# A fourth group gathered in the second experts' phase, and a new order at the heads of phases

### Which function is being tuned?

```python
x = x + _L0_xattn_ref(ctx_2048, _layernorm(x), ...)   # 8 heads of 16, context 256 wide
x = x + _L0_ffn_ref(_layernorm(x), ...)               # top 1 of 8 experts, 512 hidden, gelu
x = x + _L1_xattn_ref(_layernorm(x), ctx_2048, ...)   # 16 heads of 64, null key and value, norm of the output
x = x + _L1_ffn_ref(_layernorm(x), ...)               # top 2 of 8, 176 hidden, and a shared expert of 352
x = x + _L2_xattn_ref(_layernorm(x), ctx_2048, ...)   # rmsnorm, projection, patches spread over the tokens
x = x + _L2_ffn_ref(_layernorm(x), ...)               # top 2 of 8, 256 hidden, silu gate
x = x + _L3_xattn_ref(_layernorm(x), ctx_2048, ...)   # 16 heads of 8 over context and own keys
x = x + _L3_ffn_ref(_layernorm(x), ...)               # top 1 of 8, 256 hidden, relu
```

### Which lines change?

`gathered_here` goes from 3 to 4 for the second experts (l1f), so that l2d gathers four groups in place of five. In l2d VectorE takes the logits of group g-2 behind the arrival of group g+2 and the row scales, no longer ahead of them. In l1a and l3a the first gathers go two tiles deep before the first rstd, and the depth grows with the steps; in l1a the keys of tile 0 are projected ahead of everything else, and GpSimd clears `zeros` behind the first gathers. The four first slot loads behind l0a, l2d and l3a are split between SyncE's and ScalarE's queues. In l0f the patch statistics are taken a tile at each step, where they were taken four tiles at a time. Not shown: the bookkeeping of semaphores, and l3a's GpSimd program, which changes as l1a's.

```diff
-def load_slots(core, sp, k):
+def load_slots(core, queue, k, engine=None):
...
-    row = core.nc.sync.value_load(core.slot_rows[0:1, k:k + 1], min_val=0, max_val=NE * REGION - P)
-    sp.dma_start(core.xs[:, s % core.slot_bufs, t, :], core.table[bass.ds(row, P), :])\
+    row = (engine or core.nc.sync).value_load(core.slot_rows[0:1, k:k + 1], min_val=0, max_val=NE * REGION - P)
+    queue.dma_start(core.xs[:, s % core.slot_bufs, t, :], core.table[bass.ds(row, P), :])\
...
-            dispatch.first_slots(sp)
+            dispatch.first_slots(sp, range(GT // 2))
...
+            dispatch.first_slots(act_eng, range(GT // 2, GT), nc.scalar)
...
 class Arrivals:
+    GATHERED_AHEAD = 2
...
+    def gather_up_to(self, pool, i):
+        while self.asked < min(i, TILES):
+            self.gather(pool, self.asked)
+            self.asked += 1
+
+    def first_gathers(self, pool, tiles):
+
+        self.gather_up_to(pool, self.GATHERED_AHEAD)
+        for i in range(tiles):
+            self.rstd_out(pool, i)
+            self.gather_up_to(pool, i + self.GATHERED_AHEAD + 1)
+
+    def next_gathers(self, pool, i, step):
+
+        self.gather_up_to(pool, i + min(self.GATHERED_AHEAD + 1 + max(0, step), Y_BUFS + 1))
...
-                if patches and i % GT == 2 and i // GT < GROUPS:
-                    patches.take_in(dve, i // GT)
+                if patches and 2 <= i < 2 + TILES:
+                    patches.take_in(dve, i - 2)
...
             for s, v in loaded:
                 pe.wait_ge(s, v)
+            project_k(0, 0)
+            project_k(0, 1)
...
-            for i in range(Y_BUFS):
-                arrivals.gather(pool, i)
-            for i in range(AHEAD1 - 3):
-                arrivals.rstd_out(pool, i)
-                arrivals.gather(pool, i + Y_BUFS)
+            arrivals.first_gathers(pool, AHEAD1 - 3)
+            nc.gpsimd.memset(zeros[:, :], 0.0).then_inc(core.zeros_ready, 1)
             for j in range(-3, TILES + 2):
...
-                if tile(j + AHEAD1 + Y_BUFS):
-                    arrivals.gather(pool, j + AHEAD1 + Y_BUFS)
+                arrivals.next_gathers(pool, j + AHEAD1, j)
...
-                if g >= 2:
-                    dispatch.logits_out(dve, g - 2)
                 if first_here <= g + 2 < GROUPS:
                     arrive(g + 2)
                 if 1 <= g <= GROUPS:
                     row_scale(g - 1)
+                if g >= 2:
+                    dispatch.logits_out(dve, g - 2)
...
-L1_FFN = Experts("l1f", 176, ACT.Silu, top=2, gated=True, shared=352, front=3, gathered_here=3)
+L1_FFN = Experts("l1f", 176, ACT.Silu, top=2, gated=True, shared=352, front=3, gathered_here=4)
```

More of the change, by code:

```diff
@@ L398, in owners, with first_slots @@
             .then_inc(self.done["owners"], 1)
-    def first_slots(self, sp):
+    def first_slots(self, queue, tiles=range(GT), engine=None):
         core = self.core
-        sp.wait_ge(self.done["owners"], self.at["owners"] + 1)
+        queue.wait_ge(self.done["owners"], self.at["owners"] + 1)
         for b in range(ROW_BUFS):
-            sp.wait_ge(core.scattered[b], core.scattered_before[b])
-        for t in range(GT):
-            load_slots(core, sp, t)
+            queue.wait_ge(core.scattered[b], core.scattered_before[b])
+        for t in tiles:
+            load_slots(core, queue, t, engine)
     FIRST_LATE, LAST_WINDOW = TILES - 1, TILES + 4
@@ L502, in __init__ @@
         self.steps = 1 if cfg is None else cfg.top + 1
+        self.asked = 0
         if cfg is None:
@@ L1712, in turning_fills @@
                   ("keys", j + 2, 0), ("keys", j + 2, 1), ("query", j + 2, 0), ("query", j + 2, 1), ("x", j + 3, 0)]
-    fills = [fill for fill in fills if 0 <= fill[1] < TILES]
+    first = [("keys", 0, 0), ("keys", 0, 1)]
+    fills = first + [fill for fill in fills if 0 <= fill[1] < TILES and fill not in first]
     return {fill: n for n, fill in enumerate(fills)}
@@ L1904, in _ @@
                     project_v(j + 1, 1)
-                if tile(j + 2):
+                if tile(j + 2) and j + 2 > 0:
                     project_k(j + 2, 0)
                     project_k(j + 2, 1)
+                if tile(j + 2):
                     project_q(j + 2, 0)
@@ L1960, in _ @@
             act_eng.wait_ge(done["cleared"], at["cleared"] + 1)
+            kt_out(0, 0)
+            kt_out(0, 1)
             for j in range(-3, TILES + 1):
@@ L1981, in _ @@
         def _(pool):
-            nc.gpsimd.memset(zeros[:, :], 0.0).then_inc(core.zeros_ready, 1)
             G = nc.gpsimd
@@ L2200, in load, with take_in @@
             .then_inc(self.core.ctx_in[g % 2], 16)
[L2202 to L2212, removed]
+    def take_in(self, dve, i):
+        V, g, t = self.core.nc.vector, i // GT, i % GT
+        b = g % 2
+        if t == 0:
+            dve.wait_ge(self.core.ctx_in[b], (g // 2 + 1) * 16)
+            dve.wait_ge(self.done["patched"], self.at["patched"] + g - 1)
+        V.bn_stats(self.stats[:, b, t, :], self.ctx[:, b, t, :]).then_inc(self.done["ctx_stats"], 1)
+        dve.wait_ge(self.done["ctx_stats"], self.at["ctx_stats"] + i + 1)
+        ins = V.bn_aggr(self.mv[:, b, t, :], self.stats[:, b, t, :])
+        if t == GT - 1:
+            ins.then_inc(self.done["ctx_measured"], 1)
     def make(self, pool, g):
@@ L2250, in ends_phase @@
         values = self.core.depool_signals.values
-        values["ctx_stats"] += GROUPS
+        values["ctx_stats"] += TILES
         values["ctx_measured"] += GROUPS
@@ L2825, in _ @@
             updated = done["updated"], at["updated"]
[L2826 to L2830, removed]
+            arrivals.first_gathers(pool, AHEAD3 - 4)
             pool.wait_ge(core.slots_cleared, (NE + LAST_CLEAR) * 16)
@@ L2834, in _ @@
                     arrivals.rstd_out(pool, j + AHEAD3)
-                if tile(j + AHEAD3 + Y_BUFS):
-                    arrivals.gather(pool, j + AHEAD3 + Y_BUFS)
+                arrivals.next_gathers(pool, j + AHEAD3, j)
                 if tile(j - 1):
```

### What does the profiler show before the change?

The page is one execution under the profiler, slowest core; times in us unless marked ns, Lnnn a source line. Parts: engine busy times, 40 slices in busy tenths (PEclk is TensorE's granted clock), DMA queues, the critical chain, the costliest instruction groups (busy, mean ns, idle before and its releaser), DMA issues. The chain is left out here.

```text
span 1628.2 us, 47951 instructions
## 1 busy us (share of the span) xinstructions
PE 1361.6 (84%) x16834; PEld 1136.8 (70%) x16834; DVE 1070.1 (66%) x3211; ACT 754.0 (46%) x2053; POOL 668.9 (41%) x917
## 2 busy tenths in 40 slices
PE   5999589699999999999669995650995699999666
PEld 4878389677777877877549964540995477777566
DVE  5888566266767677667547746661654799898544
ACT  3655254344444344444216635320442588888333
POOL 2465536512322442432540055765002554743526
PEclk9999699899999999999789998755998799999779
DMA  9950144254434410000013315211332211211142
GB/s 336 379 185 16 34 118 122 68 202 178 170 137 166 191 56 14 23 25 2 22 43 94 111 53 176 68 48 47 89 93 71 89 41 38 63 36 36 48 123 70
DMA packets 130777, 157.96 MB, mean 97 GB/s; under 512 B 24543, under 2 KB 114658, under 8 KB 125040
## 3 DMA queue, kind: packets, MB, share of 16 engines
q1 hardware_dynamic: 114928, 126.23, 23.1%
q0 software_dynamic: 13024, 27.46, 5.5%
q10 hardware_dynamic: 2592, 1.20, 0.3%
HBM read 70.64 MB, written 84.63 MB: 95 GB/s over the span
## 5 line engine op out<-in xcount | busy, mean ns | idle before, releaser
L252 POOL DMA_INDIRECT slots<-carried,dest x160 | 156.7, 979 | 61.0 <-issue 44.8
L1848 PEld LDWEIGHTS l1a_t_ps<-l1a_ctx,s_l1a_w_k 128*128 128x128 f32 x1024 | 118.3, 194 | 25.2 <-issue 25.2
L1848 PE MATMUL l1a_t_ps<-l1a_ctx,s_l1a_w_k 128*128 128x128 f32 x1024 | 124.3, 280 | 0.0
L517 POOL DMA_INDIRECT l3a_y_back<-answers,back x64 | 64.2, 1003 | 135.6 <-DMA answers<-y_sb 119.6
L1838 PE MATMUL l1a_vo_ps<-s_l1a_w_v,l1a_ctx 128*64 128x512 f32 x512 | 116.9, 598 | 0.0
L1947 ACT ACTIVATE l1a_kt<-l1a_t_ps,s_l1a_null_k 128x512 f32<-128x512 f32 x64 | 44.0, 687 | 129.2 <-PE l1a_t_ps L1848 129.2
L2782 ACT ACTIVATE l3a_probs<-l3a_s_ps,l3a_least 128x128 f32<-128x128 f32 x384 | 102.3, 406 | 1.9 <-DVE l3a_least L2856 1.9
L242 POOL TENSOR_SCALAR carried<-carried,mean_var,rstd 128x128 f32<-128x128 f32 x96 | 84.0, 882 | 5.2
L2674 PEld LDWEIGHTS l3a_t_ps<-ident,l3a_probs 128*128 128x128 f32 x512 | 60.8, 149 | 35.7 <-issue 21.0
L2775 ACT ACTIVATE l3a_pt<-l3a_t_ps 128x512 f32<-128x512 f32 x128 | 71.2, 607 | 27.7 <-PE l3a_t_ps L2674 26.9
L2856 DVE TENSOR_REDUCE l3a_least<-l3a_s_ps 128x8 f32<-128x1024 f32 x64 | 74.7, 1210 | 8.3 <-PE l3a_s_ps L2687 8.2
(11 more groups left out here) (468 smaller groups left out, 3818.2 us busy)
## 6 DMA issues: line engine op xcount, KB each, us to landing
last_slots<-l1a_zeros SPq DMA_DIRECT2D x33, 1064.0 KB
slots<-l0a_zeros SPq DMA_DIRECT2D x8, 2112.0 KB
xs<-slots SPq DMA_DIRECT2D x181, 64.0 KB, 1.9
answers<-y_sb SPq DMA_DIRECT2D x43, 256.0 KB, 2.4
xs<-last_slots SPq DMA_DIRECT2D x39, 133.0 KB, 2.2
l0a_ctx<-in_ctx_t SPq DMA_DIRECT2D x32, 128.0 KB, 6.0
l0f_patch_ctx<-in_ctx_tok SPq DMA_DIRECT2D x8, 512.0 KB, 4.6
l1a_ctx<-in_ctx_t SPq DMA_DIRECT2D x32, 128.0 KB
```

What stands on the lines that cost most here:

```text
L252: core.nc.gpsimd.indirect_dma_start(core.table[:, :], bass.IndirectOffsetOnAxis(ap=core.dest[:, k, i:i + 1], axis=0), self.sent_rows[:, i, ...
L517: core.nc.gpsimd.indirect_dma_start(self.y_back[:, i % Y_BUFS, k, :], None, core.answers[0:self.cfg.tiles * P, :], bass.IndirectOffsetOnAx ...
L1848: mm = mmul(bank_of("keys", i, half)[:, c * P:(c + 1) * P], io["w_k"][:, part, col:col + P], ctx_sb[:, i % SLOTS, part, :], start=(part == ...
```

### What were the times without the change?

| | |
|---|---|
| median of 3 runs | 1628.86 us (1628.05 to 1633.04) |
| profiled execution: its time, its span | 1630.0 us, 1628.2 us |
| TensorE matmul, weight load | 1361.6 us (84%), 1136.8 us (70%) |
| VectorE | 1070.1 us (66%) |
| ScalarE | 754.0 us (46%) |
| GpSimd | 668.9 us (41%) |
| granted TensorE clock, mean | 0.908 |

### What was predicted before the run?

No engine was taken to bound the whole kernel; where the change acts, GpSimd's queue and waits at phase heads do. Gains of 6.5 + 9 + 7.5 + 3 = 26 us, a little lost again, gave 1605 us, range 1594 to 1617.

### Faster or slower?

Run time went down by 1.4%.

The kernel after the change takes 1608.88 us, the median of 4 runs (1605.22 to 1609.74), where the kernel before takes 1629.59 us (1628.05 to 1633.04) beside it: so the medians lie 20.7 us apart. The ratio taken over all the runs is 0.9862, with a 95% interval of 0.9843 to 0.9881, which is 22.5 us (19.4 to 25.6). The profiled execution took 1605.22 us, with a span of 1603.4 us and a mean granted clock of 0.918; it is the fastest of the four, 3.7 us under their median.

A forecast was written before the change was run, and what follows sets the result against it.

The forecast's parts named there:

- The fourth group and l2d: l2d: starts about 7 us late, but scatters run back to back; its end moves from 1127.5 to about 1120, gaining 6 to 7.
- The head of l3a: l3a: TensorE waits 19.6 us for its first normalised tile; eight fewer gathers ahead of the first rstd give 9 us.
- The head of l1a: l1a: TensorE's 14.3 us wait at the phase's head was to shrink by 7 to 8 us.
- Both named causes: Head of l1a: four gathers and the clearing of zeros leave, and keys are projected in the wait; together 7 to 8 us.
- First slots over two queues: Splitting the first slot loads takes perhaps 1 us from each of three waits such as the 13.8: 3 us.
- Patch statistics tile by tile: l0f: taking the patch statistics tile by tile was counted as nothing.
- The feared way to end slower: l2d 7 us late, loop winning nothing back, patches stalling l0f, shallow gathers eating heads' gain: about 1637 us; slower 0.03.

### Why the prediction held in its sum and missed in its terms

The program's phases are l0a, l0f, l1a, l1f, l2d, l2f, l3a and l3f: attention steps (l2d is a depool) in turn with experts. The main cause of the 20.7 us is that waits were shortened at the heads of l1a and l3a and in VectorE's loop of l2d, not the fourth group that the change is named after. With the heads of l1a and l3a alone the kernel before fell to 1616.45 us, 0.8% less. With the new order of logits in l2d alone it fell to 1623.75 us, 0.4% less. With the fourth group gathered in l1f alone it rose to 1635.32 us, 0.35% more. The forecast was 1605 us within 1594 to 1617; 1608.88 was measured.

**The fourth group and l2d: the mechanism was right, the size 6.5 where 10.3 was measured.** The step said that l1f would end 7 us later; it ended 6.8 later. It said that l2d would win this back because VectorE's next arrival (adding a group's answers to its rows) fills its wait for logits (the router's scores), so that GpSimd's scatters run back to back. That is what the trace shows: waits for logits fell from 21.8 to 3.5 us, and GpSimd's idle time ahead of the first two units of scatters, each for rows that VectorE places together, from 7.8 to 0.8 us. The term that was too small is how early rows are placed: the first unit's scatters were expected some 43.6 us into l2d and began 41.4 us into it (1030.08 less 988.64), the second unit was expected placed at 63.6 us and was at 60.7. That is 2.2 us of the 3.8; 0.7 more came between the last scatter and the next phase (8.2 us for 8.8), and most of the rest was in the forecast itself, whose own times, an end moved from 1127.5 to 1120, give 7.5 and not 6.5. What the step did not separate is which half earns: in the old order the fourth group made l1f and l2d together about 5 us longer (317.4 for 312.5), since GpSimd then waited 10.2 us ahead of the first unit; in the new order they are 2.7 us shorter with it (302.2 for 304.9), read from single traces. Here fewer gathers paid only once placing the rows was no longer the limit.

**The head of l3a: 9 was forecast and came at the second tile, but 7.3 were left at the end.** The step counted eight gathers of 1.25 us less one arrival of 1 us. GpSimd's first rstd did start 9.4 us sooner, 7.6 us into the phase for 17.0. The first tile gets less of that. VectorE adds two tiles before it normalises the first; before, both adds were done long ahead of the rstd, and now they are not. The timeline of the kernel after shows it:

```profile
1235.51 0.57 POOL L568 TENSOR_TENSOR rstd<-l3a_arrival_var,minus_half 128x1 f32<-128x1 f32 x1
...
1236.75 0.74 DVE L556 SCALAR_TENSOR_TENSOR carried<-l3a_y_back,share,carried 128x128 f32<-128x128 f32 x2 [1.66 <-DMA l3a_y_back<-answers,back]
...
1237.95 0.33 DVE L2870 TENSOR_SCALAR l3a_xn<-carried,mean_var,rstd 128x128 f32<-128x128 f32 x1
```

The rstd of the first tile is ready at 1236.08, but VectorE stands waiting for the second tile's answers (1.66 us), adds them, and normalises the first tile only at 1237.95. So TensorE's wait fell from 19.6 to 12.0 us, by 7.6. The second tile makes this good. TensorE took it 21.6 us into the phase before, and takes it 12.2 us into it after, 9.4 sooner:

```profile
1266.52 0.45 PE L2706 MATMUL l3a_t_ps<-ident,l3a_xn 128*128 128x128 f32 x1 [3.01 <-DVE l3a_xn L2849]
```

is the kernel before, and

```profile
1240.13 0.45 PE L2731 MATMUL l3a_t_ps<-ident,l3a_xn 128*128 128x128 f32 x1 [1.26 <-DVE l3a_xn L2870]
```

the kernel after. What the step had wrong is that this lead lasts: it is 8.3 us from the sixth tile to the twelfth and 7.2 us over the last ten, and with only the heads changed 8.0 us from the seventh to the twelfth and 6.4 at the end of the phase. The forecast allowed for a little loss, by later tiles that wait for shallower gathers; that is not what the trace shows, as TensorE waits for a normalised tile at the first two alone (13.3 us in 2 waits). In the later part of l3a most tiles follow one another by 7.3 to 7.5 us. In the kernel after four of them take 9.0 us, each in a stretch of 20 us whose mean granted clock was 0.91, where the stretches at 7.3 us mostly have 1.00. The kernel before has four such tiles too, but not all at the same places, so single traces of this phase differ by such steps. What of the lead is lost to them, and what between the second tile and the sixth, was not tried apart.

**The head of l1a: 7 to 8 was forecast, 6.5 measured.** Both named causes are seen. From the first instruction of VectorE in the phase to its first normalised tile it took 10.3 us (305.26 to 315.60) and takes 6.6 (305.10 to 311.72). The scores of the first tile follow by more than that, as the keys are there already:

```profile
325.40 1.29 DVE L2026 TENSOR_REDUCE l1a_top<-l1a_s_ps 128x8 f32<-128x512 f32 x2 [5.02 <-PE l1a_s_ps L1819]
```

is the kernel before, 20.1 us into the phase, and

```profile
318.56 1.29 DVE L2050 TENSOR_REDUCE l1a_top<-l1a_s_ps 128x8 f32<-128x512 f32 x2 [0.91 <-PE l1a_s_ps L1842]
```

the kernel after, 13.5 us into it: 6.7 us sooner, and 6.5 are left at the end of the phase.

**First slots over two queues: 3 was forecast, about 1 at each of three places; 2.2 came at one.** SyncE issues these loads 1.1 us apart (198.16, 199.29, 200.39 and 201.49 in the kernel before). From the last scatter of l0a to the next phase it takes 4.4 us in the two traces with the split and 6.6 us in the four without, and TensorE's first wait of l0f fell with it (13.85 us before, 11.77 after, and 11.81 in the other kernel that has the split). At the other two places nothing was gained: behind l3a it takes 8.3 us in all six traces, and behind l2d 8.2 us in the three with the fourth group, one of them without the split, and 8.8 in the others. The Trainium skill, "DMA: Bandwidth & Descriptors", section "Issuing engines are not separate DMA queues", says that issuing on several engines saves only the time to issue; the rows behind l0a agree, 2.2 us for the issue of two loads.

**Patch statistics tile by tile: nothing was forecast, 2.4 us were lost.** With them by group again and all else as after, l0f took 103.1 us instead of 105.5, and its waits for patch context and for slots behind the first were gone. The step put this at nothing without a reason, and left out what a group's end releases: GpSimd begins with the first group 22.5 us into l0f and not 15.6, and SyncE issues the loads of context that reuse a group's buffer 4 to 9 us later. That the slot loads behind them in SyncE's queue come late for the same reason fits TensorE's two new waits for slots (0.9 and 2.3 us), but was not tried apart.

The measured terms are 10.3 for l1f and l2d, 7.3 for l3a, 6.5 for l1a and 2.2 for the slots, less 2.4 for the patches: 23.9 us, where the forecast had 26. That the sum came so close is in part luck, as one term was 3.8 us too small and the other four together 5.9 too large. The spans of the two traced executions differ by 24.8 us. The medians differ by 20.7, as the traced execution of the kernel after is the fastest of its four, 3.7 us under the median; the reason for that stays open. The interval of the ratio, 19.4 to 25.6 us, holds both.

The feared way to end slower did come true in half: the later start of l2d and the patches cost 6.8 and 2.4 us. It failed in that the loop won it back.

### What carries over to other kernels?

Before work is moved off an engine's queue, look at what that queue waits for where it idles: here moving eight gathers made the kernel slower until an in-order engine stopped waiting for a result with independent work behind the wait. At a phase's head, count what stands in each in-order queue ahead of the first tile's chain, on every engine of the chain; then follow the second tile and the last one too, as a loss at the first can be made good at the second (7.6 and 9.4 us here) and a lead can shrink by the end (7.3). And when a step is spread finer, follow the buffer that its end releases, not its busy time.

### What did the runs show of the hardware?

Most gathers of 128 rows cost GpSimd 0.94 us, and another 0.30 us pass to the next one, in the unbroken series of 24 to 40 of them in l1f and l2d in both kernels; behind other work of GpSimd, in l1a and l3a, a gather mostly takes 1.07 us. A scatter in a series costs 0.96 and 0.30. VectorE was let go 1.5 us after the bar of the last gather of l1f had ended (983.16 to 984.68), and 1.6 to 2.8 us after it at the heads of l1a and l3a. From the last scatter of l2d to the first instruction of the next phase it takes 8.2 us in the three traces with four groups gathered in l1f and 8.8 in the three with three; why is open. Tiles of l3a that follow one another by 7.3 us take 9.0 in places, in stretches with a mean granted clock of 0.91 for 1.00. Not expected was how much l0a, the phase in which the inputs are first loaded, differs between traces of the same code: 199.6 and 205.7 us.
